# The oldest convolution tap made by GpSimd, the newest added by VectorE out of PSUM

**Profiler page.** One profiled execution on the slowest core, in us unless ns is written; L12 is line 12 of the kernel. 1 busy time (PEld: TensorE's weight loads), 2 busy tenths in 40 slices (PEclk: granted clock), 3 DMA queues, 4 the chain that ended last, 5 costly groups with the idle time before them and its releaser, 6 DMA issues. The chain is left out here.

```text
span 2957.2 us, 46375 instructions
## 1 busy us (share of the span) xinstructions
PE 2643.2 (89%) x16888; PEld 1108.3 (37%) x16888; DVE 2205.0 (75%) x2699; ACT 1983.1 (67%) x3769; POOL 1442.1 (49%) x1997
## 2 busy tenths in 40 slices
PE   7899999999558769999999978967999999999897
PEld 4122222223247522222222236922555554443333
DVE  7999999996235379999999754266899995555567
ACT  4699999997124339999999933465777774225544
POOL 5666666651546356666666232804698883000100
PEclk9799999999889879999999988987999999999999
DMA  4211111113322231111111152121555551431000
GB/s 132 56 35 37 39 39 39 36 30 79 42 74 75 81 114 28 28 26 25 27 28 31 37 160 57 37 92 29 195 180 185 184 185 50 103 98 44 1 0 29
DMA packets 194656, 204.33 MB, mean 69 GB/s; under 512 B 68774, under 2 KB 147494, under 8 KB 194286
## 3 DMA queue, kind: packets, MB, share of 16 engines
q1 hardware_dynamic: 158014, 162.68, 19.2%
q0 software_dynamic: 36256, 38.62, 4.8%
q10 hardware_dynamic: 160, 0.07, 0.0%
HBM read 148.56 MB, written 48.28 MB: 67 GB/s over the span
## 5 line engine op out<-in xcount | busy, mean ns | idle before, releaser
L832 DVE TENSOR_REDUCE a_mx<-a_att_s 128x2 f32<-128x1024 f32 x930 | 1084.3, 1218 | 72.5 <-PE a_att_s L700 70.5
L811 ACT ACTIVATE a_att_pt<-a_att_st 128x512 f32<-128x512 f32 x2048 | 1085.2, 603 | 72.7 <-PE a_att_st L729 57.3
L729 PE MATMUL a_att_st<-a_qst,a_kst 50*128 50x512 bf16 x2048 | 649.8, 385 | 4.3 <-ACT a_att_pt L811 1.6
L716 PE MATMUL a_att_av<-a_att_pt,a_att_vst 128*32 128x256 f32 (+1 forms) x7168 | 628.5, 422 | 8.3
L700 PE MATMUL a_att_s<-a_kst,a_qst 48*128 48x512 bf16 x1984 | 564.0, 389 | 15.4 <-DVE a_mx L832 9.3
L729 PEld LDWEIGHTS a_att_st<-a_qst,a_kst 50*128 50x128 bf16 x2048 | 151.9, 94 | 543.8 <-ACT a_att_pt L811 453.2
L2654 POOL TENSOR_TENSOR g_xn<-m2s_hs,m2s_cb 128x1024 f32<-128x1024 f32 x128 | 299.0, 2363 | 70.0 <-DVE m2s_hs L2618 70.0
L2618 DVE TENSOR_TENSOR_SCAN m2s_hs<-m2s_da,m2s_bps 128x1024 f32<-128x1024 f32 x128 | 287.3, 2279 | 11.9 <-PE m2s_bps L2521 9.7
L716 PEld LDWEIGHTS a_att_av<-a_att_pt,a_att_vst 128*32 128x32 f32 x7168 | 143.1, 108 | 328.7 <-ACT a_att_pt L811 199.4
L2494 PE MATMUL m2s_yps<-g_xn,g_ident 128*128 128x512 f32 x512 | 241.6, 594 | 4.6 <-POOL g_xn L2654 4.6
L574 POOL TENSOR_TENSOR g_area<-g_area 128x512 f32<-128x512 f32 x248 | 172.8, 697 | 142.3 <-ACT g_area L802 127.7
(11 more groups left out here) (614 smaller groups left out, 3974.9 us busy)
## 6 DMA issues: line engine op xcount, KB each, us to landing
m2s_cb<-m_bc SPq DMA_DIRECT2D x128, 512.0 KB, 4.3
f_share<-f_comb_rows SPq DMA_DIRECT2D x128, 128.0 KB, 3.0
f_xs<-f_sent SPq DMA_DIRECT2D x20, 396.0 KB, 6.3
a_qst<-a_qstk POOLq DMA_DIRECT2D x122, 64.0 KB, 2.3
a_kst<-a_kstk POOLq DMA_DIRECT2D x122, 64.0 KB, 2.4
a_qstk<-a_qkv_part SPq DMA_DIRECT2D x16, 384.0 KB, 3.5
f_sent<-g_area SPq DMA_DIRECT2D x26, 198.0 KB, 2.5
a_kstk<-a_qkv_part SPq DMA_DIRECT2D x32, 128.0 KB
```

Source lines behind the costliest of these rows:

```text
L716: mm = pe.matmul(av[32 * gr:32 * gr + 32, at], vst[u][:, kt, h, :], pt[:, 4 * (kt % 4) + 2 * half + h, at], start=kt == 0, stop=kt == 7)
L729: pe.matmul(st[:, e % 3, :], kst[u][64 * h:64 * h + STACK, kt * P:(kt + 1) * P], qst[u][64 * h:64 * h + STACK, half * CH:(half + 1) * CH], ...
L811: act.activation(pt[:, e % 16, :], st[:, e % 3, :], ACT.Exp, scale=scale).then_inc(exp_done, 1)
L832: dve.tensor_reduce(mx[:, par, 2 * cut:2 * cut + 2], s1[:, cut % 2, :, :], AX.X, ALU.max).then_inc(s1_used, 1)
```

**Starting point.**

| | before |
|---|---|
| time, median of 3 (lowest to highest) | 2966.45 us (2966.29 to 2967.1) |
| profiled execution, its own time / its span | 2958.98 us / 2957.2 us |
| stage `m2i`, VectorE's taps, first start to last | 1954.6 to 1989.1 us |
| stage `m3i`, VectorE's taps, first start to last | 2714.9 to 2749.9 us |
| busy over 1950 to 1992 us (42.0 us) | PE 30.3, VectorE 33.1, ScalarE 36.5, GpSimd 0.1 us |
| busy over 2712 to 2753 us (41.0 us) | PE 31.1, VectorE 32.7, ScalarE 36.9, GpSimd 1.3 us |
| busy over the whole span | PE 89%, VectorE 75%, ScalarE 67%, GpSimd 49% |

**Reference program.**

```python
# layer 2
xz = x @ W_in
xb, z = jnp.split(xz, 2, axis=-1)
xp = jnp.pad(xb, ((0, 0), (D_CONV - 1, 0), (0, 0)))       # D_CONV = 4
xc = sum((xp[:, k:k + L, :] * conv_w[:, k] for k in range(D_CONV))) + conv_b
xb = silu(xc)
# layer 3: the same, with K = 4
xp, z, Bp = jnp.split(x @ Win, 3, axis=-1)
xpad = jnp.pad(xp, ((0, 0), (K - 1, 0), (0, 0)))
xs = silu(sum((xpad[:, k:k + l, :] * conv_w[:, k] for k in range(K))) + conv_b)
```

**Change tried.** Per half and chunk, GpSimd multiplies the oldest tap (`cw[:, i, 0]` times `xb` shifted by three) into `acc[..., 0, :]`, once ScalarE's copy into `xb` is there. VectorE adds taps 1 and 2 from `xb` and, as its last operation, tap 3 straight out of PSUM (`px`). ScalarE's scaled copy is gone. TensorE may overwrite a bank of `px` only when VectorE's third operation of the chunk two before has read it; earlier it waited for the two ScalarE operations.

```diff
@@ -2189,7 +2189,7 @@
         zt = s.sb("zt", [P, 2, 2, CH]) if z_kept is None else None
         px, pz = s.ps("px", [P, 2, 2, CH]), s.ps("pz", [P, 2, 2, CH])
         padded, x_ready, z_ready = s.sem("padded"), s.sem("x_ready"), s.sem("z_ready")
-        xb_done, newest, tap, z_done, silu_done = (s.sem(x) for x in ("xb_done", "newest", "tap", "z_done", "silu_done"))
+        xb_done, oldest, tap, z_done, silu_done = (s.sem(x) for x in ("xb_done", "oldest", "tap", "z_done", "silu_done"))
         z_stored = [s.sem(f"z_stored{u}") for u in range(2)]
         cols = lambda c: slice(c * CH, (c + 1) * CH)
         with nc.Block() as block:
@@ -2208,6 +2208,16 @@
             @block.gpsimd
             def _(pool):
                 pool.memset(xb[:, :, :, 0:3], 0.0).then_inc(padded, 1)
+                pool.wait_ge(padded, 1)
+                pool.wait_ge(w.here, w.all)
+                for c in range(NCH):
+                    b, u = c // 2, c % 2
+                    for i in range(2):
+                        pool.wait_ge(xb_done, 2 * c + i + 1)
+                        if c >= 2:
+                            pool.wait_ge(tap, 6 * (c - 2) + 1 + i)
+                        pool.tensor_scalar(acc[:, i, c % 2, 0, :], xb[:, i, b, u * CH:(u + 1) * CH], cw[:, i, 0:1], None,
+                                           ALU.mult).then_inc(oldest, 1)
 
             @block.tensor
             def _(pe):
@@ -2216,7 +2226,7 @@
                     for i in range(2):
                         if c >= 2:
                             pe.wait_ge(xb_done, 2 * (c - 2) + i + 1)
-                            pe.wait_ge(newest, 2 * (c - 2) + i + 1)
+                            pe.wait_ge(tap, 6 * (c - 2) + 4 + i + 1)
                         pe.matmul(px[:, c % 2, i, :], win[:, i, :], g.xn[:, cols(c)], start=True, stop=True).then_inc(x_ready, 1)
                     for i in range(2):
                         if c >= 2:
@@ -2235,11 +2245,12 @@
                         for i in range(2):
                             if k == 0:
                                 dve.wait_ge(xb_done, 2 * c + i + 1)
-                                dve.wait_ge(newest, 2 * c + i + 1)
+                                dve.wait_ge(oldest, 2 * c + i + 1)
                             else:
                                 dve.wait_ge(tap, 6 * c + 2 * (k - 1) + i + 1)
-                            dve.scalar_tensor_tensor(out=acc[:, i, c % 2, k + 1, :], in0=xb[:, i, b, u * CH + k:(u + 1) * CH + k],
-                                                     scalar=cw[:, i, k:k + 1], in1=acc[:, i, c % 2, k, :],
+                            x = px[:, c % 2, i, :] if k == 2 else xb[:, i, b, u * CH + k + 1:(u + 1) * CH + k + 1]
+                            dve.scalar_tensor_tensor(out=acc[:, i, c % 2, k + 1, :], in0=x,
+                                                     scalar=cw[:, i, k + 1:k + 2], in1=acc[:, i, c % 2, k, :],
                                                      op0=ALU.mult, op1=ALU.add).then_inc(tap, 1)
 
             @block.scalar
@@ -2250,10 +2261,6 @@
                     for i in range(2):
                         act.wait_ge(x_ready, 2 * c + i + 1)
                         act.copy(xb[:, i, b, 3 + u * CH:3 + (u + 1) * CH], px[:, c % 2, i, :]).then_inc(xb_done, 1)
-                        if c >= 2:
-                            act.wait_ge(tap, 6 * (c - 2) + 1 + i)
-                        act.activation(acc[:, i, c % 2, 0, :], px[:, c % 2, i, :], ACT.Copy,
-                                       scale=cw[:, i, 3:4]).then_inc(newest, 1)
 
                 def gate(c):
                     for i in range(2):
```

**After the run.** About level: a run takes 0.41% more time than it did.

| | before | after |
|---|---|---|
| time, median (lowest to highest), 9 runs each | 2967.32 us (2962.9 to 2972.1) | 2980.74 us (2975.34 to 2984.44) |
| ratio | | 1.0041, 95% interval 1.003 to 1.0051 |
| span of the profiled execution | 2957.2 us | 2976.2 us |
| stage `m2i`, its first instruction to the first of the next stage | 1951.1 to 1992.2: 41.1 us | 1959.1 to 2004.0: 44.9 us |
| stage `m3i`, the same | 2711.7 to 2751.6: 39.9 us | 2724.2 to 2769.3: 45.1 us |

The kernel became slower by 0.41%, 12.2 us of 2967.3 us (worked out from the ratio, whose interval is 8.9 to 15.1 us; the two medians differ by 13.4 us). Of the 19.0 us between the two spans, 3.8 + 5.2 = 9.0 us lie in the two stages that were changed.

What follows compares the result with a forecast made beforehand. ScalarE set the convolution stages' 4.33 us a chunk; after the change VectorE's 4.06 us should. Waits removed -4.4, stage starts +0.2, earlier last gate -0.3: -4.5 us, or 2962.0 us, between 2959.5 and 2966.5 us.

Steps and rivals of the forecast that it cites:

- the scan speaks against it: Forecast's ground against SBUF blocking: VectorE's scan operations spread only from 2259 to 2287 ns with GpSimd at work beside them.
- strongest rival: Both convolution stages: GpSimd operations hold VectorE off SBUF for their whole length, giving 2981.5 us; slower had chance 0.07.
- GpSimd's 609 ns: Start of each convolution stage: GpSimd's operation replaces a scaled copy of about the same length; 0.1 us lost per stage.
- matmul, copies and SiLU fit into the 4.06 us: TensorE's wait for VectorE's last tap before refilling a bank: the work fits VectorE's next chunk, so no cost was counted.
- the 4.5 us of the sum: Forecast's net gain over both convolution stages: -4.4 + 0.2 - 0.3 = -4.5 us, or 2962.0 us.
- The rival's price: SBUF blocking in both convolution stages: 32 x 0.609 = 19.5 us lost against 4.4 us won, giving 2981.5 us.

**Why the prediction was wrong.**

The forecast was 2962.0 us, a gain of 4.5 us, with a range of 2959.5 to 2966.5 us. Measured were 2980.74 us against 2967.32 us for the kernel before, a ratio of 1.0041 (1.003 to 1.0051).

**The main cause.** GpSimd and VectorE got in each other's way in SBUF. The new GpSimd operation reads SBUF while VectorE adds taps with both inputs in SBUF, and both then take longer. Shown by taking only this away: with VectorE's two middle taps reading their second input from PSUM, which leaves out the running sum and keeps the number, size and waits of all operations, the two stages took 77.2 us in place of 90.0 us (before: 81.0 us). GpSimd's operations then took 1.56 to 1.57 us and not up to 2.70 us, VectorE's 0.74 to 0.75 us and not up to 1.18 us. In the second stage, read instruction by instruction, 11 of VectorE's 48 operations are stretched, by 4.1 us together. VectorE's waits for GpSimd are 1.9 us longer than without the collision (7.8 against 5.9 us). These two make 6.0 of the 6.9 us (45.1 against 38.2 us) that the collision costs there.

The Trainium skill says this on its page "SBUF — State Buffer", section "Who interferes with whom": a VectorE instruction with two SBUF inputs contends with a GpSimd instruction that reads SBUF; one with at most one SBUF input, outside the modes that use two ports, doesn't. The traces agree on which pairs collide. They don't agree in full with its section "SBUF: two separate sides", by which the first to start holds the shared pair of ports for its whole instruction and the other blocks fully: a VectorE operation that began 0.12 us after a GpSimd operation of 1.56 us took 1.10 us, and was done 0.34 us before it.

**The step that failed first: "the scan speaks against it".** The forecast named the collision as its strongest rival and set it aside because VectorE's scan kept an even length with GpSimd beside it. But the scan's second input, `m2s_bps`, is declared in PSUM in the kernel (`s.ps("bps", ...)`), and its first, `m2s_da`, in SBUF; the row names both. It has one SBUF input and is no witness for operations that have two. The rows were right, the likeness wasn't.

**The second: "GpSimd's 609 ns".** The forecast priced GpSimd's new operation by a row of the kernel before, a `tensor_scalar` of the same size, and so took it too short by a factor of 2.6. 609 ns was a clip by two constants; the tap is a multiplication by a per-partition weight and took 1.56 us. On the same data the clip took 0.61 us and the multiplication by a constant 1.49 us, and longer rows that move its start changed nothing, so the form of the operation sets it. Which part of the form, the kind of arithmetic or the number of constants, wasn't separated. By itself the length costs at the start of a stage, where VectorE has nothing else to do: its first operation began 4.4 and 4.7 us into the two stages, where it began 3.5 and 3.2 us into them before. That is some 1.2 us lost per stage, and the forecast counted 0.1 us. In mid-stage the length alone cost nothing: without the collision the stages ran at 3.95 us a chunk with 1.56 us, and with it at 4.32 us a chunk with the multiplication by a constant and with the clip alike. The Trainium skill, page "GPSIMD Engine Reference", section "Engine selection", calls one-input operations roughly line-rate: the clip (0.61 us, against VectorE's 0.74 us for a tile of this size) fits that, and the multiplication doesn't.

**The third: "matmul, copies and SiLU fit into the 4.06 us".** TensorE now refills a bank of `px` only when VectorE's last tap has read it, and the forecast priced this wait at nothing, since the work behind it would be done while VectorE adds the next chunk's taps. That holds without the collision, where GpSimd took 1.56 us (3.95 us a chunk), and with the multiplication by a constant, which grew to no more than 2.05 us (4.32 us a chunk, 81.8 us for the two stages). It fails where GpSimd's operations grow to 2.70 us: then the refill, the copy, two GpSimd operations and VectorE form a loop, seen as 7.4 us of TensorE waiting for VectorE in the second stage. With the newest tap added first and the bank released after it, the stages took 83.7 us in place of 90.0 us, so with the late release the collision cost 6.3 us more (the order of the taps, and with it which operations meet, changed too). A price of the late release without GpSimd isn't shown. With ScalarE making the oldest tap out of the padded buffer the two stages took 85.1 us, 4.1 us above before, but there no copy waited for a late bank: ScalarE's own round had grown from 4.33 to 4.65 us, since its scaled copy waited for its own copy.

**What held.** ScalarE had set the period, 4.33 us a chunk, and VectorE read PSUM without loss (0.74 us). With the collision gone the stages are 3.8 us shorter than before, against the 4.5 us of the sum. But with the multiplication by a constant, with the newest tap first and the bank released early, and with the clip the middle of the stage ran at 4.32 to 4.33 us a chunk, as before the change: VectorE's 3.95 us plus some 0.35 us for the one operation per chunk that GpSimd held up. The relief of ScalarE was real and was paid back in SBUF.

**The rival's price.** Its 2981.5 us comes within 1 us of the measured time, but by chance: it charged VectorE 0.609 us for each of 32 operations in full, where VectorE lost about 0.37 us at each of 9 operations of the first stage and 11 of the second, and the rest came by waits.

**What stays open.** The stages explain 9.0 us of the 12.2 us, which lies inside the interval of 8.9 to 15.1 us. GpSimd's operation with the weight grew by up to 1.14 us, the one with a constant by 0.56 us. The traces show that two of VectorE's operations went ahead of the first at full speed and one ahead of the second; why, from the same start, isn't known. The weight alone doesn't decide it, since with the newest tap added first the operation with the weight also grew by only 0.22 to 0.58 us in places.

**What to carry to other kernels.**

Before work goes from ScalarE to GpSimd, look at what VectorE does at that time: if its operations read two SBUF tensors, GpSimd is not a free engine, and a row that clears it must have the same number of SBUF inputs. Price an operation by a row of the same form, arithmetic and scalar operand included, and not by one of the same name and size. When a consumer reads PSUM directly, look where that read stands in its chain, since it now decides when the bank can be refilled: read last, it cost nothing until GpSimd's operations were stretched to 2.70 us; with the read moved to the front the stages were 6.3 us shorter. And when an experiment moves work to another engine, look at the waits that this adds there before reading its time as the price of something else.

**What the runs showed of the hardware that was not expected.**

- GpSimd's `tensor_scalar` on 128x512 float32: 0.61 us as a clip by two constants, 1.49 us as a multiplication by a constant, 1.56 us by a per-partition weight.
- The collision stretches both sides: GpSimd's operation from 1.56 to up to 2.70 us, VectorE's from 0.74 to between 0.99 and 1.18 us. A VectorE operation with one input in SBUF and one in PSUM kept 0.73 to 0.75 us beside GpSimd in every run.
- GpSimd's growth follows the VectorE operations that go ahead of it: 1.14 us where the last of them ended 1.35 us after GpSimd's start, 0.56 us where it ended 0.70 us after it.
- With four two-SBUF operations of VectorE and two GpSimd operations per chunk, one VectorE operation per chunk was stretched and the chunk took 4.32 us in place of 3.95 us, with GpSimd's clip of 0.61 us as with its multiplication of 1.49 us.
